# A fourth PSUM bank for the maxima of the first pair of heads, and four maxima between pieces of projections

## What was changed

`FIRST_PARTS` puts four maxima ahead of each of the first six pieces and three ahead of the last two, in place of three ahead of the first four and four ahead of the others. Up to the first exponential, maxima and rows go round four banks, `zbank` being the fourth; from there on, round three. `places()` gives each entry the bank whose last use is oldest, and the waits for a bank go by that. The first weighted sum of a batch waits until the last maximum in `zbank` has been reduced. The exponentials' two slots change places, so that the first one stands where `qf0` was and the second where `qf1` was, each with a wait of its own.

```diff
@@ -114,8 +114,8 @@
     return slice(half * LD, (half + 1) * LD)
 
 
-FIRST_PARTS = [("v", 1, 3), ("qc1", 0, 3), ("q1", 0, 3), ("k1", 0, 3),
-               ("qf0", 0, 4), ("qf0", 1, 4), ("qf1", 0, 4), ("qf1", 1, 4)]
+FIRST_PARTS = [("v", 1, 4), ("qc1", 0, 4), ("q1", 0, 4), ("k1", 0, 4),
+               ("qf0", 0, 4), ("qf0", 1, 4), ("qf1", 0, 3), ("qf1", 1, 3)]
 PARTS = {"v": 2, "qf0": 2, "qf1": 2, "qf2": 2, "qf3": 2, "kf2": 2}
 
 
@@ -186,10 +186,25 @@
 DVE_ORDER = reciprocals_later()
 RING = [e for e in ORDER if e[0] in ("max", "row", "turn")]
 RING_AT = {e: n for n, e in enumerate(RING)}
+N_FIRST = sum(e[0] in ("max", "row") for e in ORDER[:ORDER.index(("exp", 0, 0))])
+
+
+def places():
+
+    place, former, last = {}, {}, [-1] * (MBANKS + 1)
+    for n, e in enumerate(RING):
+        banks = range(MBANKS + (n < N_FIRST))
+        at = min(banks, key=lambda i: last[i])
+        place[e], former[e], last[at] = at, RING[last[at]] if last[at] >= 0 else None, n
+    return place, former
+
+
+PLACE, SAME = places()
 NRING, NRED = len(RING), sum(e[0] == "max" for e in RING) + 1
 LAST_TURN = ("turn", PAIRS - 1, 0)
 RED_AT = {e: sum(f[0] == "max" or f == LAST_TURN for f in RING[:n + 1]) for n, e in enumerate(RING)}
 NEXP = PAIRS * NU
+LAST_IN_Z = max(RED_AT[e] for e in RING if PLACE[e] == MBANKS)
 
 
 TILE = 128
@@ -363,9 +378,10 @@
         known = sb("known", [P, NTILE])
 
         ps = [ctx.enter_context(nc.psum_tensor(f"ps{i}", [P, 2 * BANK], F32)) for i in range(4)]
-        eslot = [ps[2], ps[3]]
+        eslot = [ps[3], ps[2]]
         mbank = [ps[0][:, 0:BANK], ps[0][:, BANK:2 * BANK], ps[1][:, 0:BANK]]
         zbank = ps[1][:, BANK:2 * BANK]
+        mbank.append(zbank)
 
         s_const = sem("s_const")
         s_wqk = [sem(f"s_wqk{n}") for n in range(4)]
@@ -739,16 +755,16 @@
 
             def ring_slot(b, entry):
 
-                n = RING_AT[entry]
-                if n >= MBANKS:
-                    kind, p, _ = former = RING[n - MBANKS]
+                former = SAME[entry]
+                if former is not None:
+                    kind, p, _ = former
                     if kind == "row":
                         pe.wait_ge(s_mrow, cur(b, PAIRS, p + 1))
                     elif kind == "turn" and former != LAST_TURN:
                         pe.wait_ge(s_zt, cur(b, PAIRS - 1, p + 1))
                     else:
                         pe.wait_ge(s_red, cur(b, NRED, RED_AT[former]))
-                return mbank[n % MBANKS]
+                return mbank[PLACE[entry]]
 
             def max_unit(b, p, m):
 
@@ -785,8 +801,8 @@
                 i, k = p % SLOTS, p * NU + n
                 if n == 0:
                     pe.wait_ge(s_mrow, cur(b, PAIRS, p + 1))
-                if k == 0:
-                    pe.wait_ge(s_act, cur(b, N_ACT, ACT_AT["qf1"]))
+                if k < 2:
+                    pe.wait_ge(s_act, cur(b, N_ACT, ACT_AT[("qf0", "qf1")[k]]))
                 pe.wait_ge(s_exp, cur(b, NEXP, k - 1))
                 pb = [eslot[k % 2][:, a * BANK:(a + 1) * BANK] for a in range(HB)]
                 rows = [slice(a * HROW, (a + 1) * HROW) for a in range(HB)]
@@ -816,6 +832,8 @@
                     pe.wait_ge(s_vone, b + 1)
                 if n == 0:
                     pe.wait_ge(s_keep, cur(b, PAIRS, p))
+                if p == 0 and n == 0:
+                    pe.wait_ge(s_red, cur(b, NRED, LAST_IN_Z))
                 e, own = es[:, (p * NU + n) % ERING], n < NSELF
                 if own:
                     pe.wait_ge(s_cut, cur(b, PAIRS * NSELF, p * NSELF + n + 1))
@@ -1185,12 +1203,11 @@
 
                 def maxima_rows(p):
 
-                    n = RING_AT["row", p, 0]
-                    act.wait_ge(s_ring, cur(b, NRING, n + 1))
+                    act.wait_ge(s_ring, cur(b, NRING, RING_AT["row", p, 0] + 1))
                     if p >= 2:
                         act.wait_ge(s_sc, cur(b, NEXP, (p - 1) * NU))
                     for t in range(NT):
-                        last = nc.scalar.activation(mrow[p % 2][:, t * P:(t + 1) * P], mbank[n % MBANKS][:, 0:P],
+                        last = nc.scalar.activation(mrow[p % 2][:, t * P:(t + 1) * P], mbank[PLACE["row", p, 0]][:, 0:P],
                                                     ACT.Copy, scale=inblock[:, t:t + 1])
                     last.then_inc(s_mrow, 1)
 
@@ -1214,7 +1231,7 @@
                     s = RING_AT["turn", p, 0]
                     act.wait_ge(s_ring, cur(b, NRING, s + 1))
                     act.wait_ge(s_ys, cur(b, PAIRS, p))
-                    tv = mbank[s % MBANKS].rearrange("p (n d) -> p n d", d=ZW)
+                    tv = mbank[PLACE["turn", p, 0]].rearrange("p (n d) -> p n d", d=ZW)
                     nc.scalar.activation(zt[:], tv[:, :, 0:VW], ACT.Copy).then_inc(s_zt, 1)
 
                 for kind, p, n in ORDER:
@@ -1400,7 +1417,7 @@
                     s = RING_AT["max", p, m]
                     n, a = divmod(m, HB)
                     dve.wait_ge(s_ring, cur(b, NRING, s + 1))
-                    pb = mbank[s % MBANKS]
+                    pb = mbank[PLACE["max", p, m]]
                     if n >= 2 * NT:
                         dve.sem_inc(s_held, 1)
                         for t, col in MAX_SELF[n - 2 * NT]:
```

## What the kernel has to compute

```python
q = _heads(x @ Wq + bq)
k = _heads(x @ Wk + bk)
v = _heads(x @ Wv + bv)
att = jnp.einsum('bhqd,bhkd->bhqk', q, k) * scale
causal = jnp.tril(jnp.ones((T, T), bool))
att = jnp.where(causal[None, None], att, -jnp.inf)
y = jnp.einsum('bhqk,bhkd->bhqd', jax.nn.softmax(att, axis=-1), v)
qc = _heads(x @ Wcq + bcq)
kc = _heads(cross_input @ Wck + bck)
vc = _heads(cross_input @ Wcv + bcv)
attc = jnp.einsum('bhqd,bhkd->bhqk', qc, kc) * scale
y = y + jnp.einsum('bhqk,bhkd->bhqd', jax.nn.softmax(attc, axis=-1), vc)
```

## Where the time went without the edit

| what | value |
|---|---|
| median of 3 runs | 2289.46 us |
| the profiled execution | 2287.69 us, span 2286.0 us |
| TensorE matmuls (PE) | 2169.5 us busy, 95% of the span |
| VectorE (DVE) | 1366.7 us, 60% |
| ScalarE (ACT) | 1102.2 us, 48% |
| granted TensorE clock | 0.994 |
| PE idle ahead of L773, released by DVE L1412 | 8.6 us, 16 times |
| PE idle ahead of L773, released by DVE L1408 | 7.7 us, 24 times |
| PE idle ahead of L770, released by DVE L1408 | 6.2 us, 8 times |
| PE idle ahead of L773, released by DMA into `hq` | 5.4 us, 8 times |
| PE idle ahead of L800, released by ACT L1122 | 4.3 us, 8 times |
| PE idle ahead of L857, released by ACT L1178 | 3.3 us, 8 times |
| one batch, 596 to 602 us | PE busy 4.33 of 6 us |
| the same, 602 to 608 us | PE busy 4.98 of 6 us |
| the same, 608 to 614 us | PE busy 5.32 of 6 us |
| loads `hk<-staged` from issue to landing, 574 to 612 us | 2.5 us, median |
| loads `hq<-scr_qc` from issue to landing, 574 to 612 us | 5.4 us, median |
| one batch, 620 to 640 us | PE busy 19.66 of 20 us, DVE 17.02 |

### Profiler output for the unedited kernel

One profiled execution on the slowest core, in us unless ns is written; L12 is line 12 of the kernel. 1 busy time (PEld: TensorE's weight loads), 2 busy tenths in 40 slices (PEclk: granted clock), 3 DMA queues, 4 the chain that ended last, 5 costly groups with the idle time before them and its releaser, 6 DMA issues. The chain is left out here.

```text
span 2286.0 us, 51067 instructions
## 1 busy us (share of the span) xinstructions
PE 2169.5 (95%) x16290; PEld 1352.2 (59%) x16291; DVE 1366.7 (60%) x3905; ACT 1102.2 (48%) x1680; POOL 367.5 (16%) x628
## 2 busy tenths in 40 slices
PE   8999999999899999999999999999999899799998
PEld 4555554556455555555555645554555455499997
DVE  2588357844785458635883478357844685255554
ACT  1267524761477227732674257524762377233332
POOL 1011111111111111111111111111111111122222
PEclk9999999999999999999999999999999999899999
DMA  7440025102520162005300350026102520655553
GB/s 235 155 164 25 2 106 200 48 2 85 198 71 2 47 234 73 2 11 189 130 25 9 141 180 25 1 97 209 48 2 85 198 71 2 221 181 182 183 182 109
DMA packets 115763, 235.75 MB, mean 103 GB/s; under 512 B 19614, under 2 KB 42655, under 8 KB 113344
## 3 DMA queue, kind: packets, MB, share of 16 engines
q1 hardware_dynamic: 112112, 224.23, 29.3%
q0 software_dynamic: 3408, 8.41, 1.0%
HBM read 154.04 MB, written 73.17 MB: 99 GB/s over the span
## 5 line engine op out<-in xcount | busy, mean ns | idle before, releaser
L1201 ACT ACTIVATE es<-ps 128x1024 f32<-128x1024 f32 (+1 forms) x704 | 665.3, 984 | 250.7 <-PE ps L809 181.4
L1412 DVE TENSOR_REDUCE craw<-ps 128x1 f32<-128x512 f32 x1024 | 636.7, 684 | 115.0 <-PE ps L773 115.0
L773 PE MATMUL ps<-hk,hq 64*128 64x512 f32 x1024 | 391.4, 450 | 24.7 <-DVE craw L1412 8.6
L807 PE MATMUL ps<-hq,hk 64*128 64x512 f32 x1024 | 325.0, 440 | 2.2 <-ACT es L1201 2.2
L1408 DVE CUSTOM_DVE_ANT_0 ps<-ps,causal 128x512 f32<-128x512 f32 (+3 forms) x512 | 236.2, 518 | 91.4 <-PE ps L770 91.0
L773 PEld LDWEIGHTS ps<-hk,hq 64*128 64x128 f32 x1024 | 174.7, 184 | 194.8 <-DVE craw L1412 129.3
L809 PE MATMUL ps<-mrow,minus 64*128 64x512 f32 x1024 | 285.8, 391 | 0.0
L837 PE MATMUL ps<-es,vca 128*17 128x256 f32 x4096 | 276.6, 382 | 1.2 <-ACT es L1201 0.3
L661 POOL TENSOR_SCALAR_AFFINE_SELECT es<-es 128x256 f32<-128x256 f32 x256 | 99.0, 406 | 659.5 <-ACT es L1201 659.4
L1731 ACT ACTIVATE hT<-ph,b1s 128x128 f32<-128x128 f32 x312 | 89.2, 369 | 182.8 <-PE ph L1694 182.8
L809 PEld LDWEIGHTS ps<-mrow,minus 64*128 64x128 f32 x1024 | 166.0, 186 | 10.1
(11 more groups left out here) (210 smaller groups left out, 2838.3 us busy)
## 6 DMA issues: line engine op xcount, KB each, us to landing
w1s<-in_w1T SPq DMA_DIRECT2D x39, 1024.0 KB, 5.4
hk<-scr_kc SPq DMA_DIRECT2D x64, 512.0 KB, 5.1
scr_kc<-staged SPq DMA_DIRECT2D x16, 1024.0 KB, 4.3
scr_qc<-staged SPq DMA_DIRECT2D x32, 512.0 KB, 4.5
scr_q<-staged SPq DMA_DIRECT2D x32, 512.0 KB, 5.3
hq<-scr_qc SPq DMA_DIRECT2D x56, 256.0 KB, 4.4
hq<-scr_q SPq DMA_DIRECT2D x56, 256.0 KB, 4.2
hk<-scr_k SPq DMA_DIRECT2D x56, 256.0 KB, 4.6
```

The costliest lines, as they stand in the source:

```text
L773: last = mm(pb, hq[i][at, T + t * P:T + (t + 1) * P], hk[i][at, T + half * BANK:T + (half + 1) * BANK], start=True, stop=True)
L807: mm(pb[a], hk[i][rows[a], T + j * P:T + (j + 1) * P], hq[i][rows[a], T:2 * T], start=True, stop=False)
L1201: nc.scalar.activation(es[:, k % ERING, :].rearrange("p (a c) -> p a c", a=HB)[:, :, 0:w], eslot[k % 2][:].rearrange("p (a c) -> p a c", a ...
L1412: last = v.reduce_max(craw[p % 2][:, t, a:a + 1, 1 + half], pb, AX.X)
```

## On the chip

New time over old: 0.9846, so faster.

| | before | after |
|---|---|---|
| median | 2288.72 us (2286.06 to 2290.59, 4 runs) | 2252.24 us (2251.84 to 2253.87, 4 runs) |
| the profiled execution | 2287.69 us, span 2286.0 us | 2252.3 us, span 2250.6 us |
| PE idle ahead of maxima, released by VectorE (three lines) | 8.6 + 7.7 + 6.2 = 22.5 us | 3.7 us |
| PE idle ahead of the first exponential scores (L800, now L816), released by ScalarE | 4.3 us | none |
| PE idle ahead of `qf` (L857, now L875), released by ScalarE's copies, 8 times | 3.3 us, at most 0.5 | 9.3 us, at most 3.0 |

The ratio is 0.9846, with an interval of [0.9834, 0.9858]: 36.5 us faster, or 4.6 us per batch.

The account below looks back on a forecast made before the run. TensorE, busy 95% of the span, was taken as the bound. Of 4.9 us of gaps and latency per batch, 0.8 was left for waits; 8 x 4.1 = 33 us, 31 booked, gave 2258 us, range 2251 to 2271.

Parts of the forecast that it names:

- Four banks let VectorE keep up: Ahead of the first exponentials: four maxima and a piece take 2.8 us on TensorE, their reductions 2.48 us on VectorE.
- `qf0` starts as before, with 20 maxima behind it and not 16: `qf0` still waits for ScalarE's copies of `q1`, starting at about 597.4 as before; 0.4 us left for that wait.
- 8 pieces, 31 maxima and one transpose need about 22.3 us: TensorE's work ahead of each batch's first exponentials, at 1.92 us a piece and 0.22 a maximum; it took 27.2 us.
- 0.8 us per batch is left for waits: Per batch, 0.4 us for ScalarE's copies ahead of `qf0`, 0.4 us for wide masked reductions and second exponential scores.
- 31 of its 33 us: Exponentials start some 4.1 us earlier per batch, 8 x 4.1 = 33 us over the kernel, of which 31 were booked.
- The wait of 0.53 us for the relu of `qf1` is one of the gaps: At the first exponential scores TensorE idles 0.53 us for the PSUM pair `qf1` leaves last, among 3.3 us of gaps.
- The loads come just in time, and nearly all of the gain stays: Loads land before they are wanted; the stretch behind the exponentials is TensorE-bound, so nearly all of 4.1 us per batch stays.

## Looking back

### Why the prediction was right, and which terms were mis-sized

The prediction was 2258 us, with a range of 2251 to 2271 us, and the kernel took 2252.24 us.

**The main cause.** The time from the first maximum of a batch to its first exponential scores fell from 27.21 to 22.44 us in the batch looked at, with the same work, and a batch as a whole went from 240.8 to 236.1 us. Bank and order do it together. With the bank and the exchanged slots but the old order the kernel took 2273.0 us, with the order and the slots but three banks 2298.9 us, with all three 2252.2 us, against 2287.6 us before. With three banks the fourth maximum of a group waits 0.55 us for VectorE. With four banks and the old order that wait goes, but the first piece of `qf0` starts no sooner: it waits for ScalarE's copies, at 12.5 us after the first maximum in both orders. The new order puts four more maxima into that time, and VectorE has their reductions behind it when the exponentials start.

**"Four banks let VectorE keep up."** Right. PE's idle time ahead of maxima, released by VectorE, fell from 22.5 to 3.7 us in the whole execution, and two groups of four were reduced in 5.08 us with no pause between them. The prediction also counted the latency of matmuls that run alone. The trace bears it out: a lone maximum of 512 columns took 0.50 us, while three in a row take 0.65 us to the start of the next piece, 0.22 us each. The Trainium skill, in "TensorE: Matmul & The Clock Gate", under "Step-by-step: what each phase is for", says that a single isolated matmul can't hide its drain while a stream of them does; the trace agrees in kind. Under "Single matmul latency" it has a formula that gives an estimate of (398 + 512) / 2.4 = 379 ns for a bf16 one of 512 columns; here the 0.50 us, for f32 operands, is what counts.

**"`qf0` starts as before, with 20 maxima behind it and not 16."** Right: `qf0`, the first piece of the next linear attention's projection, starts 12.45 us after the first maximum, 12.48 before, and ScalarE's copies do hang on the store of `k0`. In one batch of eight that store landed 2 us later and `qf0` waited 3.00 us, which the prediction did not allow for. What it did not see either is what the four maxima are worth: with four banks they turn 0.60 us of TensorE's waiting into work in each batch (the wait is 1.46 us with the old order and 0.86 with the new), and with the old order a backlog of VectorE comes on top. With the reductions of the second pair's cross blocks cut to 64 columns, the old order took 2259.9 us (2273.0 with whole ones) and the new order 2252.3 us (2252.2): of the 20.7 us between the orders, 13.1 us are VectorE's.

**"8 pieces, 31 maxima and one transpose need about 22.3 us."** This is the term that was mis-sized. TensorE was busy 11.58 + 9.99 = 21.57 us up to the first scores. The eight pieces took the 1.92 us each that were counted, so maxima and transpose took 6.2 us, where 31 x 0.22 us and the transpose make some 7. The matmuls of a pair's two heads start less than 0.01 us apart, so a fourth maximum makes a group of three (0.65 us) into one of 0.66 us, or of 0.9 us where its bank comes free late; and the last of the 31 starts together with the first scores, both at 597.88 us. A maximum in its group costs 0.20 us and not 0.22, and 30 count.

**"0.8 us per batch is left for waits."** Right in sum, by luck, in seven of eight batches: one half was for the wait for ScalarE's copies, which came out at 0.86 us; the other half was for the wide masked reductions and the second scores, and nothing came, as from `qf0` to the first scores TensorE was busy 9.99 of 9.99 us. Work and wait together are 22.4 us and not 23.1, so that 4.77 us were won up to the first scores, not 4.1. The prediction also booked 31 of its 33 us; 36.5 came.

**"The wait of 0.53 us for the relu of `qf1` is one of the gaps."** Half right. It went, but the exchange of slots that removes it is worth nothing by itself: alone, with three banks and the old order, the kernel took 2291.4 us, and its fastest run was 2287.6 us, the time before. The first scores came 0.9 us sooner, but ten reductions without a pause set the time there: the first weighted sum came 31.21 us after the first maximum, 31.18 us before the change (in a batch at the full granted clock). In the changed kernel VectorE no longer does, and the same exchange is worth 9.7 us (2261.9 us with the slots in their old places).

**"The loads come just in time, and nearly all of the gain stays."** Right. No new wait for a load showed. From the first scores to the first weighted sum it took 4.13 us, and 4.02 before; over the eight batches 34.9 us were won up to there, of the 35.4 us between the two profiled executions.

### What to carry to other kernels

A buffer more and an order that fills it belong together: here, with the slots exchanged each time, the buffer with the old order gave 14.6 us, the order with the old buffers cost 11.3 us, and both gave 36.5 us. Where an engine waits at a fixed point for something else, ask how much of the next engine's input can stand ahead of that point; it pays twice if that engine (VectorE here) would be behind later. A gap in the list of waits isn't worth its length until it is known which engine sets the time just after it: the same exchange of slots was worth nothing with three banks and the old order and 9.7 us with four and the new one.

### What the runs showed of the hardware

The scores of a pair's two heads have 64 rows each, and TensorE works on both at once: in the changed kernel's trace the first two maxima start at 575.441 and 575.444 us. So three maxima keep it 0.65 us and four, where all banks are free, 0.66 us.

The granted clock fell for a short time in kernels where nobody had changed anything heavy. With the exchanged slots alone, the profiled execution (2297.25 us, the slowest of its 10) shows it right behind the first scores. The first two lines are the 4 us before and the 4 us of the fall, the third is 2 us inside it, the fourth another batch; the kernel before has 1.00 in the same place (612 to 620 us):

```profile
611.00:615.00 4.00, 3.71 (x24) 2.22 (x23) 3.73 (x7) 3.15 (x4) 0.48 (x2) 1.00 1.04 391
615.00:619.00 4.00, 4.00 (x28) 1.98 (x30) 2.37 (x4) 1.27 (x2) 1.05 (x3) 0.57 0.19 71
616.00:618.00 2.00, 2.00 (x20) 0.66 (x18) 1.36 (x3) 1.02 (x1) 0.05 (x1) 0.50 0.04 13
...
857.00:861.00 4.00, 3.90 (x27) 1.69 (x26) 2.62 (x5) 1.56 (x3) 1.12 (x3) 0.57 0.25 95
```

0.57 is a mean of two levels, full speed (2.4 GHz) and half (1.2 GHz), most of the stretch at the lower one. TensorE was not idle before it: it was busy 3.71 of 4 us with maxima and scores. In the row of the weighted sums the 20 matmuls took 2.26 us, where they took 1.28 us before. Six such falls are in that execution, four right behind the first scores and two (at 1567 and 1809 us) just behind the start of `qf0`; apart from a stretch at the end that all eight kernels have, the kernel before has none. A batch with a fall takes 242.3 to 242.5 us, one without 240.9 or 241.0 us, so six falls are some 8 to 9 us of the 9.6 us between this execution and that of the kernel before. The ten times go the same way: the mean granted clock was 0.990 in the two slowest and 0.995 in the two fastest (2287.6 and 2289.1 us). The new order with three banks has two falls (0.64 over 4 us at 830 and at 1557 us); its batches with a fall take 243.3 us and the others 241.7 us, so that they are some 3 us of its 11.3 us, beside the 7.3 us of the stretches. What sets the falls off stays open, as no run here was made for it. The Trainium skill, in "TensorE: Matmul & The Clock Gate", under "What's actually happening", names the same two levels, and the trace agrees: 1.00 before the fall and 0.50 inside it.
